# Both attention norms on ScalarE, tanh behind the first exponentials, scatters apart from weight transfers

**Profiler page.** The page is one execution under the profiler, slowest core; times in us unless marked ns, Lnnn a source line. Parts: engine busy times, 40 slices in busy tenths (PEclk is TensorE's granted clock), DMA queues, the critical chain, the costliest instruction groups (busy, mean ns, idle before and its releaser), DMA issues.

```text
span 580.4 us, 11843 instructions
## 1 busy us (share of the span) xinstructions
PE 551.8 (95%) x3230; PEld 443.7 (76%) x3231; DVE 361.2 (62%) x846; ACT 227.6 (39%) x763; POOL 327.3 (56%) x261
## 2 busy tenths in 40 slices
PE   8878989989987999988999999999999999999997
PEld 6545765665756888867888888888888888888886
DVE  7558778778766872224656665556665556535687
ACT  0787878878886311111222222122222122233232
POOL 5477788888876255671445755474464470226660
PEclk9899999999998999999999999999999999999999
DMA  8671010000020225244266877557557210013442
GB/s 279 270 277 41 24 29 19 28 27 18 28 82 20 92 86 213 89 139 152 102 209 213 281 278 259 188 187 290 185 189 284 87 54 29 28 47 90 119 119 90
DMA packets 32897, 76.07 MB, mean 131 GB/s; under 512 B 4960, under 2 KB 21856, under 8 KB 29920
## 3 DMA queue, kind: packets, MB, share of 16 engines
q1 hardware_dynamic: 14960, 52.44, 25.2%
q10 hardware_dynamic: 14832, 14.82, 8.0%
q0 software_dynamic: 3072, 8.39, 4.7%
HBM read 54.93 MB, written 18.61 MB: 127 GB/s over the span
## 4 chain that ended last, share of the span: by engine, by line
PE 74%; POOL 6%; issue 5%; DVE 5%; DMA 5%; ACT 3%; SPq 1%; DVEq 0%; POOLq 0%; ACTq 0%
PE mid L701 14%; PE big L682 7%; PE big L683 7%; PE big L684 7%; POOL sorted_x L1537 5%; PE work L442 4%; PE big L473 4%; PE mid L486 4%; PE mid L692 4%; PE big L603 3%; PE big L604 3%; PE big L605 3%; PE work L505 3%; DMA sorted_x<-xf_all,pos 2%; PE last L498 2%
## 5 line engine op out<-in xcount | busy, mean ns | idle before, releaser
L868 ACT ACTIVATE last<-arena 128x512 f32<-128x512 f32 x47 | 28.3, 602 | 183.3 <-DVE arena L1319 183.3
L792 ACT ACTIVATE arena<-big,nmax 128x128 f32<-128x128 f32 x256 | 90.3, 395 | 4.7 <-DVE nmax L984 4.5
L701 PE MATMUL mid<-dring,arena 128*128 x376 | 88.9, 379 | 0.0
L1319 DVE TENSOR_TENSOR arena<-big,bring 128x512 f32<-128x512 f32 x47 | 32.5, 692 | 88.2 <-PE big L684 88.2
L682 PE MATMUL big<-u_hi,xsT_hi 128*128 x188 | 81.8, 435 | 0.9 <-issue 0.9
L1445 POOL TENSOR_TENSOR arena<-arena,rinv 128x1024 f32<-128x1024 f32 (+1 forms) x32 | 59.7, 1865 | 32.7 <-DVE rinv L992 32.7
L1469 POOL TENSOR_TENSOR u_lo<-arena,u_hi 128x2048 fp32r<-128x2048 f32 x16 | 74.4, 4648 | 1.3
L701 PEld LDWEIGHTS mid<-dring,arena 128*128 128x128 f32 x376 | 67.8, 190 | 7.4
L684 PE MATMUL big<-u_hi,xsT_lo 128*128 x188 | 73.5, 391 | 0.0
L683 PE MATMUL big<-u_lo,xsT_hi 128*128 x188 | 73.4, 390 | 0.0
L792 ACT ACTIVATION_READ_ACCUMULATOR arena<-big,nmax 128x1 f32 x256 | 60.2, 235 | 0.0
(11 more groups left out here) (168 smaller groups left out, 1159.4 us busy)
## 6 DMA issues: line engine op xcount, KB each, us to landing
arena<-up_w_dram SPq DMA_DIRECT2D x16, 1024.0 KB, 7.6
bring<-expert_bias_dram SPq DMA_DIRECT2D x16, 640.0 KB, 5.3
dring<-down_w_dram SPq DMA_DIRECT2D x18, 512.0 KB, 3.3
sorted_y<-arena ACTq DMA_DIRECT2D x47, 128.0 KB, 1.8
arena<-sorted_x ACTq DMA_DIRECT2D x43, 128.0 KB, 2.2
sorted_x<-dring SPq DMA_DIRECT2D x3, 1536.0 KB, 8.6
arena<-ctx_t_dram ACTq DMA_DIRECT2D x8, 256.0 KB, 2.7
dring<-up_w_dram SPq DMA_DIRECT2D x2, 1024.0 KB, 4.8
```

What stands on the lines that cost most here:

```text
L701: i = mm(mid[:, 1, 0:D], gT[:, p, c, :], dring[:, slot, c * D:(c + 1) * D], start=(c == 0), stop=(c == HC - 1))
L792: i = nc.scalar.activation(probs[:, u % 2, h, :], big[:, u % 2, h // 4, (h % 4) * CTX:(h % 4 + 1) * CTX], ACT.Exp, bias=nmax[:, u % 2, h:h ...
```

**Timings so far.**

| what | value |
|---|---|
| median of 3 runs | 578.85 us (578.63 to 579.65) |
| profiled execution | 582.2 us, span on the core 580.4 us |
| TensorE (PE) busy | 551.8 us, 95% of the span |
| VectorE (DVE) / ScalarE (ACT) / GpSimd (POOL) busy | 361.2 / 227.6 / 327.3 us |
| attention, first to last pair | about 16 to 188 us of the span |
| scatters (L1537), first and last start | 205.9 and 253.7 us |

**Reference program.**

```python
x = x + tanh(g_xattn[0]) * xattn(layernorm(x), ctx, ctx)      # 16 heads of 16, softmax over 128 keys
xf = layernorm(x)
logits = xf @ Wg                                              # 16 experts, the top 2 of each token
gates = softmax(where(top-2 mask, logits, -inf))
y = sum over e: (silu(xf @ W1[e] + b1[e]) * (xf @ W11[e] + b11[e]) @ W2[e] + b2[e]) * gates[:, e]
z = silu(xf @ Ws1 + bs1) * (xf @ Ws11 + bs11) @ Ws2 + bs2     # shared expert, hidden width 1024
x = x + tanh(g_ffn[0]) * (y + z)
```

**Patch.** Both norms are applied by ScalarE as `Identity(x * rs + off)`, with `off = -mean * rs`: VectorE stores the negated mean, GpSimd multiplies. The first two pairs of the first norm and the last two of the second stay on VectorE. Tanh follows the first unit of exponentials, and the load of the second context no longer waits for the weights of V. Behind attention, the positions are computed ahead of one shared product, the last split of xfT (`keep_xfT(LAST)`) follows the first group of scatters, and two weight loads wait for groups of scatters.

```diff
             load_raw(2)
             keep_xf(LAST)
             sp.wait_ge(split_done, 2)
+            sp.wait_ge(scattered, 16 * TOPK * GROUP)
             load_down(1)
             sp.wait_ge(w_even, 32)
+            sp.wait_ge(scattered, 16 * TOPK * 2 * GROUP)
             load_down(2)
...
             act.wait_ge(ctx_loaded, 16)
-            act.wait_ge(v_w_loaded, 16)
             act.dma_start(ctxT_1, ctx_t[1]).then_inc(ctx_loaded, 16)
...
-            act.wait_ge(gate_in_loaded, 32)
-            nc.scalar.activation(tanh_g[:, :], gates_in[:, :], ACT.Tanh).then_inc(tanh_ready, 1)
...
+            def norm_xf(j):
+                act.wait_ge(ln2_rstd, 2 * j + 2)
+                if not (isinstance(j, int) and j < 1):
+                    act.wait_ge(xf_kept, 32 * j)
+                    act.wait_ge(xfT_ps, j)
+                for b in range(2):
+                    nc.scalar.activation(xfs[:, b, :], x_all[:, 2 * j + b, :], ACT.Identity, bias=off2[:, b:b + 1],
+                                         scale=rs2[:, b:b + 1]).then_inc(xf_ready, 1)
+
+            def norm_xn(j):
+                act.wait_ge(ln1_rstd, 2 * j + 2)
+                act.wait_ge(xnT_ps, j)
+                for b in range(2):
+                    nc.scalar.activation(xn[:, b, :], x_all[:, 2 * j + b, :], ACT.Identity, bias=off1[:, b:b + 1],
+                                         scale=rs1[:, b:b + 1]).then_inc(xn_ready, 1)
...
                     copy_heads(j, u)
+                    if behind and u == 1:
+                        norm_xf(j - 1)
+                    if ahead2 and u == 1:
+                        norm_xn(j + 2)
...
             exps(0, 0)
+            act.wait_ge(gate_in_loaded, 32)
+            nc.scalar.activation(tanh_g[:, :], gates_in[:, :], ACT.Tanh).then_inc(tanh_ready, 1)
             exps(0, 1)
...
+                if nm is not None:
+                    v.tensor_scalar(nm[:, b:b + 1], mv[:, b, 0:1], -1.0, None, ALU.mult)
                 v.tensor_scalar(ve[:, b:b + 1], mv[:, b, 1:2], EPS, None, ALU.add).then_inc(done, 1)
...
-                    if behind and u < 2:
-                        ln2_apply(j - 1, u)
-                    if ahead2 and u == 1:
-                        ln1_apply(j + 2, 0)
                     if ahead and behind and u == 2:
                         copy_v(j + 1, 1 - slot)
                     if behind and u == 2:
                         copy_xfT(j - 1)
-                    if ahead2 and u == 2:
-                        ln1_apply(j + 2, 1)
...
-            shared_hidden(0, [3])
             dve.wait_ge(rank_taken, 1)
...
             v.tensor_copy(pos[:, :, :], pos_f[:, :, :]).then_inc(pos_ready, 1)
+            shared_hidden(0, [3])
             shared_hidden(1, [0])
...
+                i = g.tensor_tensor(rs2[:, tiles], ve2[:, tiles], mhalf[:, :].to_broadcast([P, n]), ALU.pow)
+                if not late:
+                    i.then_inc(ln2_pow, 1)
+                    pool.wait_ge(ln2_pow, j + 1)
+                    i = g.tensor_tensor(off2[:, :], nm2[:, :], rs2[:, :], ALU.mult)
+                i.then_inc(ln2_rstd, n)
...
-                    if behind and u < 2:
-                        rstd2(j - 1, u)
+                    if isinstance(j, int) and j == LAST and u < 2:
+                        rstd2(j - 1, slice(u, u + 1))
+                    elif behind and u == 1:
+                        rstd2(j - 1)
...
-            pool.wait_ge(onehots_ready, 1)
-            keep_xfT(LAST)
 
             pool.wait_ge(pos_ready, 1)
...
                                          in_=xf_all[:, t, :], in_offset=None).then_inc(scattered, 16)
+                if t == GROUP - 1:
+                    keep_xfT(LAST)
                 if t % GROUP == GROUP - 1:
                     pool.wait_ge(scattered, 16 * TOPK * (t + 1))
```

More of the change, by code:

```diff
@@ L206, in flamingo_layer @@
         rs2 = sb("rs2", [P, 2])
+        nm1 = sb("nm1", [P, 2])
+        nm2 = sb("nm2", [P, 2])
+        off1 = sb("off1", [P, 2])
+        off2 = sb("off2", [P, 2])
         mhalf = sb("mhalf", [P, 1])
@@ L262, in flamingo_layer @@
         ln1_var = sem("ln1_var")
+        ln1_pow = sem("ln1_pow")
+        ln2_pow = sem("ln2_pow")
         ln1_rstd = sem("ln1_rstd")
@@ L817, in load_context, with pair @@
                 act.dma_start(ctxT, ctx_t[j]).then_inc(ctx_loaded, 16)
-            def pair(j, ahead, ahead2, behind2):
+            def pair(j, ahead, ahead2, behind, behind2):
                 for u in range(UNITS):
@@ L833, in _ @@
             exps(0, 0)
+            act.wait_ge(gate_in_loaded, 32)
+            nc.scalar.activation(tanh_g[:, :], gates_in[:, :], ACT.Tanh).then_inc(tanh_ready, 1)
             exps(0, 1)
-            pair(0, True, True, False)
-            pair(1, True, True, False)
+            pair(0, True, True, False, False)
+            pair(1, True, True, True, False)
             with act.Fori(2, LAST - 1) as j:
-                pair(j, True, True, True)
-            pair(LAST - 1, True, False, True)
-            pair(LAST, False, False, True)
+                pair(j, True, True, True, True)
+            pair(LAST - 1, True, False, True, True)
+            pair(LAST, False, False, False, True)
             act.wait_ge(raw_odd, 16)
@@ L942, in carry, with norm_var @@
                 v.memset(carrier[:, :], 0.0)
-            def norm_var(src, mv, ve, b, done):
+            def norm_var(src, mv, ve, nm, b, done):
                 carry()
@@ L948, in norm_var @@
                 link(v.bn_aggr(mv[:, b, :], stats[:, b, :]))
+                if nm is not None:
+                    v.tensor_scalar(nm[:, b:b + 1], mv[:, b, 0:1], -1.0, None, ALU.mult)
                 v.tensor_scalar(ve[:, b:b + 1], mv[:, b, 1:2], EPS, None, ALU.add).then_inc(done, 1)
             def ln1_stats(j, b):
-                norm_var(x_all[:, 2 * j + b, :], mv1, ve1, b, ln1_var)
+                if not (isinstance(j, int) and j < 1):
+                    dve.wait_ge(ln1_rstd, 2 * j)
+                norm_var(x_all[:, 2 * j + b, :], mv1, ve1, None if isinstance(j, int) and j < 2 else nm1, b, ln1_var)
             def ln1_apply(j, b):
@@ L970, in ln2_stats @@
                 dve.wait_ge(o_taken, n + 1)
-                norm_var(x_all[:, n, :], mv2, ve2, b, ln2_var)
+                if not (isinstance(j, int) and j < 1):
+                    dve.wait_ge(ln2_rstd, 2 * j)
+                norm_var(x_all[:, n, :], mv2, ve2, None if isinstance(j, int) and j >= LAST - 1 else nm2, b, ln2_var)
             def ln2_apply(j, b):
@@ L1088, in last_slot @@
                 j = LAST
-                if u < 2:
-                    add_attention(j - 1, u)
                 if u == 0:
+                    add_attention(j - 1, 0)
                     row_max(j, 2)
@@ L1096, in last_slot @@
                     row_max(j, 3)
+                if u == 1:
+                    add_attention(j - 1, 1)
                     row_inv(j, 2)
+                    copy_upper(j, 1)
                     normalise_upper(j, 2)
-                    copy_upper(j, 1)
+                    ln2_stats(j - 1, 1)
                     ln2_apply(j - 1, 0)
[L1101 to L1104, removed]
                     ln2_apply(j - 1, 1)
+                    row_inv(j, 3)
                 if u == 2:
-                    row_inv(j, 3)
+                    copy_upper(j, 2)
                     normalise_upper(j, 3)
@@ L1110, in last_slot @@
                 if u == 3:
+                    copy_upper(j, 3)
                     choose_copy(j - 1)
@@ L1409, in rstd1 @@
             def rstd1(j, tiles=slice(0, 2)):
+                early = isinstance(j, int) and j < 2
                 pool.wait_ge(ln1_var, 2 * j + tiles.stop)
@@ L1413, in rstd1, with rstd2 @@
                 n = tiles.stop - tiles.start
-                g.tensor_tensor(rs1[:, tiles], ve1[:, tiles], mhalf[:, :].to_broadcast([P, n]), ALU.pow).then_inc(ln1_rstd, n)
-            def rstd2(j, b):
-                pool.wait_ge(ln2_var, 2 * j + b + 1)
+                i = g.tensor_tensor(rs1[:, tiles], ve1[:, tiles], mhalf[:, :].to_broadcast([P, n]), ALU.pow)
+                if not early:
+                    i.then_inc(ln1_pow, 1)
+                    pool.wait_ge(ln1_pow, j - 1)
+                    i = g.tensor_tensor(off1[:, :], nm1[:, :], rs1[:, :], ALU.mult)
+                i.then_inc(ln1_rstd, n)
+            def rstd2(j, tiles=slice(0, 2)):
+                late = isinstance(j, int) and j >= LAST - 1
+                pool.wait_ge(ln2_var, 2 * j + tiles.stop)
                 if not (isinstance(j, int) and j < 1):
                     pool.wait_ge(xf_ready, 2 * j)
-                g.tensor_tensor(rs2[:, b:b + 1], ve2[:, b:b + 1], mhalf[:, :], ALU.pow).then_inc(ln2_rstd, 1)
+                n = tiles.stop - tiles.start
+                i = g.tensor_tensor(rs2[:, tiles], ve2[:, tiles], mhalf[:, :].to_broadcast([P, n]), ALU.pow)
[4 more added lines that the diff above has]
+                i.then_inc(ln2_rstd, n)
             def spread_keys(j, u):
```

(4 more changed lines are left out.)

**Effect.** Faster: a run takes 1.5% less time than it did.

The kernel takes 570.79 us (570.58 to 571.94, 4 runs) against 578.78 us (578.63 to 579.65) for the kernel before, timed beside it: 8.0 us less by the medians, 8.8 us by the ratio of 0.9848 (95% interval 0.9829 to 0.9867). The profiled execution took 570.58 us with a span of 568.8 us. The profiled execution of before took 582.2 us, 3.4 us above its median, so the spans (580.4 and 568.8 us) overstate the gain; the medians count.

What follows compares the result with a forecast made beforehand. The prediction took TensorE to set the pace in attention, losing time to VectorE in each pair. Gains of 4 us in attention, 2 at the start and 4 behind attention sum to 10 us, giving 569.0 us, range 563.0 to 576.5.

Steps and rivals of the forecast that it cites:

- VectorE's queue ahead of the copy of V: Attention: TensorE's transposes of xfs idled 2.1 us in two pairs behind the copy of V, queued behind both norms.
- attention term: Attention: taking four norms per pair off VectorE wins 0.7 us for each of six pairs, 4 us.
- 1.5 us per pair: Attention: TensorE's loss to VectorE ahead of the transposes of xfs and xn, nearly all of which can go.
- discount: Attention: 0.7 us counted of 1.5 us per pair, as ScalarE keeps about 1 us slack and GpSimd gets two multiplies more.
- forecast of the other side: Attention: ScalarE blocks on GpSimd's factors, delaying probabilities; 12 us lost in six pairs against 6 won, 585 us; slower 0.07.
- start step: Start: with tanh behind the first unit, about 2 us of TensorE's 2.3 us wait for exponentials goes.
- scatter term: Behind attention: scatters end about 7.5 us earlier; TensorE regains 2.8 us of wait and about 1.5 us in matmuls, 4 us.
- slow matmuls: Behind the wait for scatters: eight matmuls took 3.19 us against 1.73 us for a later set; about 1.5 us comes back.

**Why the prediction was right in direction and size, and where its steps were off.**

The prediction was 569.0 us with a range of 563.0 to 576.5 us; 570.8 us was measured. Its sum, 4 us in attention, 2 us at the start and 4 us behind attention, came near in part by luck, because one term was too small and two too large: the same three parts, each changed alone, gave 8.2, -0.7 and 1.6 us by their ratios.

**Main cause: VectorE's queue ahead of the copy of V, as forecast.** TensorE idled about 1 us per pair until VectorE had copied V, and VectorE came to that copy late because a norm of xn stood ahead of it: 0.59 us of waiting for GpSimd's factor and 1.12 us for the norm itself. With the norms alone moved to ScalarE the kernel took 572.1 us against 580.6 us. What is shown beyond the forecast is why the move helps. With all norms left on VectorE and only the first norm of xn put behind the copies the kernel already took 573.8 us. So freeing the copy of V is worth 6.8 of the 8.5 us. What moving to ScalarE adds, 1.7 us by the medians, is not clear of the spread of single runs (571.4 to 573.7 us against 572.7 to 574.3 us); in single traces the last pair, whose slots were also reordered, is 0.9 us shorter and each loop pair 0.16 us (20.58 against 20.74 us).

**And about half of that is a hold-up between VectorE and GpSimd.** In the trace before, the norm started at 117.97 us, 0.07 us after GpSimd began to spread keys (a masked copy of 128x512), and ended 0.16 us after GpSimd had finished, in 1.12 us; where GpSimd was made to wait until it had ended, the same norm took 0.41 us and the kernel 577.3 us against 581.0 us. The gain has an interval of 2.4 to 5.5 us, a third to four fifths of the 6.8 us. The Trainium skill (SBUF — State Buffer, "SBUF: two separate sides") says that VectorE and GpSimd share a pair of ports: a GpSimd instruction, or a VectorE instruction that runs in a two-port mode or reads two tensors from SBUF, takes the pair for its whole length if it starts first, and the other is blocked. The trace agrees on what starts first: the norm at 117.97 us was held to GpSimd's end, and another norm that began at 34.48 us, 0.15 us ahead of a GpSimd instruction of 1.96 us, took 0.36 us. In which mode the norm ran no view shows.

**The attention term was mis-sized.** The prediction counted 0.7 us for each of six pairs, 4 us, because ScalarE would have little slack left. With the norms alone pairs 1 to 5 were 6.7 us shorter together and the last pair 0.9 us, while pair 6, which has no norm of xn, stayed at 19.9 us: about 1.3 of the 1.5 us per pair that TensorE had lost came back. The discount was too large: ScalarE had waited 8.2 us in about 2.3 pairs for probabilities, the norms (0.59 us each, forecast as at most 0.6 us) were put into that wait, and 1.6 us of it are left. The forecast of the other side, ScalarE blocking on GpSimd's factors and delaying the probabilities, came in pair 0 alone: there ScalarE waited 0.8 us for a factor, and TensorE 2.3 us for probabilities instead of 0.9 us. With the norms left on VectorE behind the copies pair 0 took 13.9 us against 15.0 us with the norms on ScalarE. In the loop idle time ahead of the norms was 0.2 us in 50 us.

**The start step failed.** It said that about 2 us of TensorE's wait of 2.3 us for the first exponentials would go with tanh moved behind them. With the start alone changed the kernel took 581.25 us against 580.62 us, ratio 1.0012 (0.9996 to 1.0029). ScalarE's first function brings a table load of 1.28 us. Before, it ran ahead of a wait of 4.9 us for the gates that tanh needs; now the exponentials come first and it stands behind the first row maximum, from 14.28 us, so the exponentials start at 15.4 to 15.6 us. The old order had them at 14.8 to 16.2 us in five traces. I had read one trace at the late end of that spread and not seen the table load: without it, 14.3 instead of 16.2 us would have been the 2 us of the forecast. The Trainium skill (ScalarE: Activation LUTs, "What ACT_TABLE_LOAD costs") gives 1283 ns for the load, as the trace does (1283 ns). It adds a drain of about 1380 ns; in this trace the exponentials begin 0.02 us behind the load, so none shows behind the load.

**The scatter term was too large.** It said that the scatters would end 7.5 us earlier and that TensorE would get back 2.8 us of wait and 1.5 us of slow matmuls. With that part alone the kernel took 578.8 us, 0.9973 (0.9958 to 0.9989) of the time before, or 1.6 us less. That the gain stays below what the scatters win was right. But the scatters ended only 4.0 us earlier: the first came 2.0 us sooner instead of 4, and the 5.6 us of waiting behind the first group became 2.9 us, most of it the last split. And once the wait for rows was gone, TensorE waited for VectorE's additions and for issue instead: 3.8 us in all where it had been 4.3 us, so most of the 1.6 us is not traced to a wait. The slow matmuls (granted clock 0.72 in 256 to 262 us before) were not a fixed cost: the execution with the start alone changed had the same wait of 2.8 us and a clock of 1.00 in that stretch.

By the ratios the parts sum to 8.2 + 1.6 - 0.7 = 9.1 us in one set of runs, against 8.8 us for the whole in another, whose interval (0.9829 to 0.9867) reaches from 7.7 to 9.9 us; no run shows that the parts hinder each other.

**What to carry to other kernels.**

Before work is moved to another engine, ask what stands behind it in its own queue: a two-line move to behind the copy that TensorE waited for won 6.8 us of the 8.5 us that four norms on another engine won. Look at the spread of one instruction's duration (here 0.36 to 1.43 us for the same norm), since the long ones can point to a neighbour that holds it up, and letting that neighbour wait (here 0.7 us) can pay. A wait that a trace shows ahead of an instruction may hide a table load or other work, which comes onto the path once the wait is gone; and a gain of under a microsecond between two single traces is no gain until it is timed.

**What the runs showed of the hardware that was not expected.**

A norm of 128x256 on VectorE took 0.41 us, but 1.12 us (and up to 1.43 us in other pairs) where GpSimd was in an instruction over wide tiles, and making GpSimd wait was worth 3.7 us to the kernel. The held norms ended just behind GpSimd's instruction: at 119.09 us behind 118.93 us, at 112.40 us behind 112.25 us, at 123.68 us behind 123.53 us. Not every pair of instructions does this. Beside GpSimd's power of 128x2 (4.84 to 6.08 us) a norm at 5.45 us took 0.42 us, and statistics of a tile took 0.42 to 0.43 us in all 32 cases; one at 109.27 us before, for instance, with GpSimd in a normalisation from 108.59 to 110.48 us.

TensorE's granted clock differed between executions of the same code: 0.72 in 256 to 262 us of one execution, 1.00 in the same stretch of another behind the same wait of 2.8 us. Over nineteen executions of the kernel before the mean granted clock lay between 0.990 and 1.000, and the one at 1.000 was the fastest, at 578.3 us.
